# GNN with attention and two GCN layers: sort counted in pairs, row stages as two-buffer pipelines

## The diff under test

In the sort, the running table takes the counts of two tiles at a time: one copy of it on ScalarE serves both, and the rank of the second tile is counted over 256 columns (its own and those of the tile before). The one-hots for counts and degrees are BF16. The column numbers that they are compared with are read from PSUM bank 6. SyncE loads `r_row` ahead of `node_row`, and sends the 128 small loads of `qidx` in the groups 2 to 9, no longer at the end. The three row stages are unrolled pipelines with two buffers; their work is divided anew between the engines, the biases are added by TensorE, the result of the first norm stays in SBUF, and `h` stays in `acc1`, where the aggregation adds to it, so that neither the memset of `acc1` nor the loads of `h` and `x1` are needed. `h1` is stored by the queue of GpSimd, and the result goes directly to the output. The second aggregation takes over what the first prepared.

```diff
-        ohr = [carve(G2 * (6 + i), G2).rearrange("p (t d) -> p t d", t=GT) for i in range(2)]
-        dlo_oh = [carve(G2 * (8 + i), G2).rearrange("p (t d) -> p t d", t=GT) for i in range(2)]
+        ohr = [carve(G2 * 6 + G2 // 2 * i, G2 // 2, BF16).rearrange("p (t d) -> p t d", t=GT) for i in range(2)]
+        dlo_oh = [carve(G2 * 7 + G2 // 2 * i, G2 // 2, BF16).rearrange("p (t d) -> p t d", t=GT) for i in range(2)]
...
-        same = [carve(at + P * i, P) for i in range(2)]
+        same = [carve(at + 2 * P * i, 2 * P) for i in range(2)]
+        at += 4 * P
+        tri2 = carve(at, 2 * P)
+        iota_ps = PS[6][:, 0:P]
         at += 2 * P
         rank = [carve(at + GT * i, GT) for i in range(2)]
         place = carve(at + 2 * GT, GT)
...
+        PR = GT // 2
 
         with nc.Block() as block:
             @block.sync
@@ -611,22 +614,27 @@
                 q5 = nid_row.rearrange("(b j g k q v) -> q k j v b g", j=4, g=4, k=4, q=4, v=2)
                 d5 = qidx[:, 0:NC].rearrange("p (b g) -> p b g", g=4)
 
+                def unit_nodes(r):
+                    q, k, j, v = r // 32, r // 8 % 4, r // 2 % 4, r % 2
+                    sp.dma_start(d5[r:r + 1], q5[q, k, j, v:v + 1], allow_slow_non_contiguous=True).then_inc(s_qx, 16)
+
                 def group(g, b):
 
+                    sp.wait_ge(s_h1, (g - 2) * CH + CH) if not isinstance(g, int) or g >= 2 else None
+                    sp.dma_start(r_b[b], r_row[bass.ds(g * G2, G2)].unsqueeze(0).to_broadcast([P, G2])).then_inc(s_rb[b], 16)
                     sp.wait_ge(s_v3, (g - 2) * KA + KR) if not isinstance(g, int) or g >= 2 else None
                     sp.dma_start(node_b[b], node_row[bass.ds(g * G2, G2)].unsqueeze(0).to_broadcast([P, G2])).then_inc(s_wb[b], 16)
-                    sp.wait_ge(s_h1, (g - 2) * CH + CH) if not isinstance(g, int) or g >= 2 else None
-                    sp.dma_start(r_b[b], r_row[bass.ds(g * G2, G2)].unsqueeze(0).to_broadcast([P, G2])).then_inc(s_rb[b], 16)
                 sp.wait_ge(s_ini, 8)
                 group(0, 0)
                 group(1, 1)
-                with sp.Fori(1, NG // 2) as i:
+                for g in range(2, 10):
+                    group(g, g % 2)
+                    for r in range((g - 2) * 16, (g - 1) * 16):
+                        unit_nodes(r)
+                with sp.Fori(5, NG // 2) as i:
                     group(i * 2, 0)
                     group(i * 2 + 1, 1)
                 group(NG - 1, 0)
-                for r in range(P):
-                    q, k, j, v = r // 32, r // 8 % 4, r // 2 % 4, r % 2
-                    sp.dma_start(d5[r:r + 1], q5[q, k, j, v:v + 1], allow_slow_non_contiguous=True).then_inc(s_qx, 16)
                 sp.wait_ge(s_qx, P * 16)
 
             @block.gpsimd
@@ -661,11 +669,12 @@
 
                 def group(g, i, b, more=True):
                     for t in range(GT):
-                        act.wait_ge(s_ct, g * GT + t + 1)
-                        if t == 0 and (not isinstance(g, int) or g >= 2):
-                            act.wait_ge(s_lk, g - 1)
-                            act.wait_ge(s_dgc, g - 1)
-                        nc.scalar.activation(state[b][:, t, :], PS[0][:, 0:NB], ACT.Copy).then_inc(s_sta, 1)
+                        if t % 2 == 0:
+                            act.wait_ge(s_ct, g * PR + t // 2 + 1)
+                            if t == 0 and (not isinstance(g, int) or g >= 2):
+                                act.wait_ge(s_lk, g - 1)
+                                act.wait_ge(s_dgc, g - 1)
+                            nc.scalar.activation(state[b][:, t // 2, :], PS[0][:, 0:NB], ACT.Copy).then_inc(s_sta, 1)
                         if more:
                             if t % 4 == 0:
                                 spread(g + 1, i + b, 1 - b, t // 4)
@@ -692,6 +701,9 @@
             @block.vector
             def _(dve):
                 si = Steps(dve, s_ini)
+                nc.vector.memset(tri2[:, 0:P], 1.0).then_inc(s_tri, 1)
+                nc.vector.tensor_copy(tri2[:, P:2 * P], tri[:]).then_inc(s_tri, 1)
+                nc.vector.tensor_copy(iota_ps, iota[:, 0:P]).then_inc(s_tri, 1)
                 si.do(nc.vector.tensor_scalar(typ4, dstT, 4.0, None, ALU.mult))
                 si.link(nc.vector.tensor_copy(dig_i, dstT))
                 si.do(nc.vector.tensor_copy(srcI, nodeT))
@@ -703,11 +715,11 @@
 
                 def onehots(g, b):
                     col = bass.ds(g * GT, GT)
-                    ge(dve, s_ct, (g - 1) * GT + 1)
+                    ge(dve, s_ct, (g - 1) * PR + 1)
                     nc.vector.tensor_tensor(ohr[b], rT[:, col].unsqueeze(2).to_broadcast([P, GT, P]),
-                                            iota[:, 0:P].unsqueeze(1).to_broadcast([P, GT, P]), ALU.is_equal).then_inc(s_oh3, 1)
+                                            iota_ps[:, 0:P].unsqueeze(1).to_broadcast([P, GT, P]), ALU.is_equal).then_inc(s_oh3, 1)
                     nc.vector.tensor_tensor(ohb[b], bT[:, col].unsqueeze(2).to_broadcast([P, GT, NB]),
-                                            iota[:, 0:NB].unsqueeze(1).to_broadcast([P, GT, NB]), ALU.is_equal).then_inc(s_oh3, 1)
+                                            iota_ps[:, 0:NB].unsqueeze(1).to_broadcast([P, GT, NB]), ALU.is_equal).then_inc(s_oh3, 1)
 
                 def group(g, i, b, more=True):
                     st = Steps(dve, s_v3, g * KA)
@@ -721,12 +733,14 @@
                             st.need(t - 1)
                         elif later or g == 1:
                             dve.wait_ge(s_v3, g * KA)
-                        st.do(nc.vector.scalar_tensor_tensor(same[t % 2], node_b[b][:, t * P:(t + 1) * P], nodeT[:, bass.ds(g * GT + t, 1)],
-                                                             tri[:], ALU.is_equal, ALU.mult, accum_out=rank[b][:, t:t + 1]))
+                        first = t - t % 2
+                        n = (t + 1 - first) * P
+                        st.do(nc.vector.scalar_tensor_tensor(same[t % 2][:, 0:n], node_b[b][:, first * P:(t + 1) * P], nodeT[:, bass.ds(g * GT + t, 1)],
+                                                             tri2[:, 2 * P - n:], ALU.is_equal, ALU.mult, accum_out=rank[b][:, t:t + 1]))
                     if later:
                         dve.wait_ge(s_dgc, g - 1)
                     nc.vector.tensor_tensor(dhi_oh[b], dhiT[:, col].unsqueeze(2).to_broadcast([P, GT, NB]),
-                                            iota[:, 0:NB].unsqueeze(1).to_broadcast([P, GT, NB]), ALU.is_equal).then_inc(s_dg, 1)
+                                            iota_ps[:, 0:NB].unsqueeze(1).to_broadcast([P, GT, NB]), ALU.is_equal).then_inc(s_dg, 1)
 
                     dve.wait_ge(s_lk, g + 1)
                     for a in range(2):
...
@@ -769,11 +784,14 @@
                     pe.wait_ge(s_lt, g * CH + CH)
                     if not isinstance(g, int) or g >= 2:
                         pe.wait_ge(s_v3, (g - 2) * KA + KR + 1)
-                    for t in range(GT):
-                        pe.wait_ge(s_sta, g * GT + t + 1)
-                        nc.tensor.matmul(PS[0][:, 0:NB], ohr[b][:, t, :], ohb[b][:, t, :], start=False, stop=True, skip_group_check=True).then_inc(s_ct, 1)
-                        last = nc.tensor.matmul(PS[2 + 2 * b + t // 8][:, (t % 8) * NB:(t % 8 + 1) * NB], ohrT[b][:, t * P:(t + 1) * P], state[b][:, t, :],
-                                                start=True, stop=True)
+                    for pr in range(PR):
+                        pe.wait_ge(s_sta, g * PR + pr + 1)
+                        for t in (2 * pr, 2 * pr + 1):
+                            last = nc.tensor.matmul(PS[0][:, 0:NB], ohr[b][:, t, :], ohb[b][:, t, :], start=False, stop=True, skip_group_check=True)
+                        last.then_inc(s_ct, 1)
+                        for t in (2 * pr, 2 * pr + 1):
+                            last = nc.tensor.matmul(PS[2 + 2 * b + t // 8][:, (t % 8) * NB:(t % 8 + 1) * NB], ohrT[b][:, t * P:(t + 1) * P], state[b][:, pr, :],
+                                                    start=True, stop=True)
                     last.then_inc(s_lk, 1)
                     pe.wait_ge(s_dg, g + 1)
                     pe.wait_ge(s_dr3, g * 2 + 2)
...
+        def centre(dve, c, n, z):
+            dve.wait_ge(s_z, n + 1)
+            nc.vector.tensor_reduce(chunk(mean, c, NCH), v3(z), AX.X, ALU.add).then_inc(s_mn, 1)
+            dve.wait_ge(s_mn, n + 1)
+            nc.vector.scalar_tensor_tensor(v3(z), over(mean, c), -1.0 / P, v3(z), ALU.mult, ALU.add).then_inc(s_ctr, 1)
+
+        def squares(act, c, n, z):
+            act.wait_ge(s_ctr, n + 1)
+            ge(act, s_var, n - 1)
+            for k in range(NCH):
+                last = nc.scalar.activation(junk[c % 2][:, k * P:(k + 1) * P], z[:, k * P:(k + 1) * P], ACT.Square,
+                                            accum_out=var[:, c * NCH + k:c * NCH + k + 1])
+            last.then_inc(s_var, 1)
+
```

(243 more changed lines are left out.)

134 lines of the change are left out of this document (17 added, 117 removed).

## The program it belongs to

```python
# layer 0, x [N, 128], 8 heads of 32
Q, K, V = x @ Wq.T + bq, x @ Wk.T + bk, x @ Wv.T + bv   # [N, 8, 32]
scores = einsum('ehd,egd->ehg', Q[src], K[dst]) / sqrt(32)
msg = einsum('ehg,egd->ehd', softmax(scores, -1), V[dst]).reshape(-1, 256)
out_e = (msg + edge_emb[edge_type]) @ Wo.T + bo
x = layernorm(x + segment_sum(out_e, src, N))
# layer 1, two GCN layers; row, col, ew also hold one loop of weight 1 for each node
def gcn(x, W, b):
    h = x @ W.T + b
    dinv = deg(col) ** -0.5
    return segment_sum((dinv[row] * ew * dinv[col])[:, None] * h[row], col, N)
y = sigmoid(gcn(relu(gcn(x, W1, b1)), W2, b2))
out = layernorm(x + y)
```

## Baseline

| what | number |
|---|---|
| median of 3 runs | 10872.23 us |
| profiled execution: its own time, span | 10868.58 us, 10866.8 us |
| TensorE, VectorE, ScalarE, GpSimd busy | 64%, 51%, 40%, 67% |
| sort, from the first scatter | 498 to 2857 us |
| attention | 2908 to 6345 us |
| windows around the three row stages | 6345 to 6526, 8540 to 8689, 10718 to 10867 us |
| gathers of the two aggregations | 3232, mean 950 ns |
| scatters of the sort | 1616, mean 1081 ns |

### One profiled run, no edit

One profiled execution on the slowest core, in us unless ns is written; L12 is line 12 of the kernel. 1 busy time (PEld: TensorE's weight loads), 2 busy tenths in 40 slices (PEclk: granted clock), 3 DMA queues, 4 the chain that ended last, 5 costly groups with the idle time before them and its releaser, 6 DMA issues. The chain is left out here.

```text
span 10866.8 us, 214580 instructions
## 1 busy us (share of the span) xinstructions
PE 6947.6 (64%) x69490; PEld 6166.7 (57%) x69490; DVE 5570.6 (51%) x14471; ACT 4341.1 (40%) x11701; POOL 7274.7 (67%) x7454
## 2 busy tenths in 40 slices
PE   6799999999677877777766643444444334444441
PEld 3599999999667766667655533333333233333331
DVE  7744454444577777777765543333333333333333
ACT  1255655556588888888866620000000000000001
POOL 0177777777777777777765517777777377777773
PEclk7555555555688888988887765555555555555555
DMA  2222222222477777777788842222222212222222
GB/s 88 74 92 87 93 87 91 93 85 93 125 206 206 206 206 206 206 206 206 206 167 151 151 93 54 52 53 52 53 52 53 54 50 52 53 52 53 52 53 71
DMA packets 501652, 1163.31 MB, mean 107 GB/s; under 512 B 180374, under 2 KB 255880, under 8 KB 474762
## 3 DMA queue, kind: packets, MB, share of 16 engines
q0 software_dynamic: 356992, 870.57, 31.6%
q1 hardware_dynamic: 142188, 280.07, 7.3%
q10 hardware_dynamic: 1949, 4.33, 0.1%
HBM read 1114.61 MB, written 46.26 MB: 107 GB/s over the span
## 5 line engine op out<-in xcount | busy, mean ns | idle before, releaser
L1402 POOL DMA_INDIRECT arena<-h_tab,sortbuf x3232 | 3069.7, 950 | 1326.5 <-issue 974.9
L1483 PE MATMUL psum<-arena 128*128 128x128 f32 x6464 | 1669.8, 440 | 2419.6 <-DMA arena<-h_tab,sortbuf 1722.0
L1483 PEld LDWEIGHTS psum<-arena 128*128 128x128 f32 x6464 | 1436.7, 327 | 2652.7 <-issue 2651.3
L638 POOL DMA_INDIRECT recs<-arena x1616 | 1747.2, 1081 | 1033.5 <-DVE arena L749 565.2
L942 ACT ACTIVATE arena<-arena,sortbuf 128x256 f32<-128x256 f32 x4864 | 2002.4, 494 | 539.5 <-PE psum L1131 528.1
L1451 DVE TENSOR_SCALAR arena<-iota,arena,keepbuf 128x128 f32<-128x128 f32 x3232 | 1119.0, 369 | 1658.6 <-PE psum L1483 1246.8
L1119 PE MATMUL psum<-arena 128*128 128x128 f32 x9728 | 1484.5, 316 | 692.2 <-DVE arena L1023 486.4
L1119 PEld LDWEIGHTS psum<-arena 128*128 128x128 f32 x9728 | 1386.6, 226 | 834.0 <-issue 624.0
L1412 ACT ACTIVATE sortbuf<-keepbuf 128x8 int32 x404 | 84.1, 208 | 3967.7 <-PE psum L1483 3946.4
L922 POOL DMA_INDIRECT sortbuf<-kv_tab,sortbuf x1216 | 1153.7, 949 | 408.4 <-issue 347.4
L774 PE MATMUL psum<-arena 128*128 128x49 f32 x3232 | 1069.8, 431 | 52.3 <-ACT arena L668 52.3
(11 more groups left out here) (256 smaller groups left out, 8909.2 us busy)
## 6 DMA issues: line engine op xcount, KB each, us to landing
arena<-node_row SPq DMA_DIRECT2D x101, 1024.0 KB, 4.7
arena<-r_row SPq DMA_DIRECT2D x101, 1024.0 KB
arena<-h_tab,sortbuf POOLq DMA_INDIRECT x3232, 2.5
recs<-arena POOLq DMA_INDIRECT x1616
sortbuf<-kv_tab,sortbuf POOLq DMA_INDIRECT x1216
keepbuf<-kv_tab,sortbuf POOLq DMA_INDIRECT x912
kv_tab<-arena SPq DMA_DIRECT2D x49, 256.0 KB, 2.0
q_tab<-arena SPq DMA_DIRECT2D x49, 128.0 KB, 1.9
```

The costliest lines, as they stand in the source:

```text
L638: nc.gpsimd.indirect_dma_start(recs, bass.IndirectOffsetOnAxis(ap=addr[b][:, t:t + 1], axis=0), rec[b][:, t:t + 1], None).then_inc(s_sc[b] ...
L1402: nc.gpsimd.indirect_dma_start(rows_in[t], None, h_tab[layer], bass.IndirectOffsetOnAxis(ap=idx[u][:, t % GE:t % GE + 1], axis=0)).then_in ...
L1483: nc.tensor.matmul(PS[t // GE][:, 0:P], ohw[t % 4], rows_in[t], start=t % GE == 0, stop=t % GE == GE - 1).then_inc(s_mm, 1)
```

## Timing with the edit

The kernel now needs 4.6% less time.

The changed kernel takes 10376.49 us, the median of 4 runs (10365.05 to 10379.61), where the kernel before, run beside it, takes 10873.77 us. The ratio is 0.9542, with a 95% interval of 0.9527 to 0.9556: 497 us less.

The account below looks back on a forecast made before the run. TensorE was taken to bound the sort at 23.4 us a group, with GpSimd next. Sort 280, tail 10, row stages 185 and memsets 18 sum to 493 us off, so 10380 us, range 10310 to 10500.

Parts of the forecast that it names:

- The sort, the main cause: Sort: TensorE bounds it at 23.4 us a group; relieved, GpSimd's scatters allow 20.6; about 280 us off.
- the tail: End of the sort: the 128 small loads move out of it, 10 us more off.
- this case: Sort: GpSimd remains blocked by VectorE's one-hots, a group at 22.2 us; the kernel then takes 10540 us.
- What relieves TensorE: Sort: BF16 one-hots and one state copy for two tiles bring TensorE under 16 us a group.
- The row stages: Three row stages, taking 181, 149 and 149 us: as pipelines, 65, 50 and 70 us off.
- the step: Row stages as pipelines: the bias products on TensorE and the squares on ScalarE set the new pace.
- The memsets: Ahead of the two aggregations: each memset blocks a gather, longest 10.2 us, median 0.94; 18 us off.
- The strongest way to a slower kernel: Attention: granted clock, 0.87 before, stays at the sort's 0.50; about 11400 us; any slower result was given 0.02.

## Review

### Why the prediction was right

The forecast was 10380 us, with a range of 10310 to 10500; measured were 10376.49. The sort came out as forecast, and in its mechanism. That the sum is right to within 4 us is luck in part: the three row stages miss their shares by 18 us down and by 13 and 21 up. The terms, one by one:

**The sort, the main cause: right, and in its mechanism.** The forecast had TensorE bounding the sort at 23.4 us a group of 16 tiles before, and GpSimd's scatters after, at 20.6 with VectorE's one-hots no longer in their way: 280 us off and 10 from the tail. The traces show 20.8 us a group and 268 us off, 7 of them in the tail, and a kernel with all of the change except the sort took 10658.9 us beside 10877.0, which leaves the sort about 277 of the 497 us. Two parts of the change are needed together. With the column numbers back in SBUF, one scatter a group took 2.95 us and one 1.68, and the changed kernel lost 224 us; the forecast had put this case at 10540 us, 160 more than its 10380, since it counted one blocked scatter a group (22.2 us) where two made it 23.1. With the column numbers in PSUM and nothing else changed, the kernel before took 10887.2 us beside 10885.1: the scatters were no longer blocked, but TensorE still needed 23.4 us a group and GpSimd waited instead. TensorE's relief (BF16 one-hots and counts in pairs) without the PSUM operand gives 23.1 us a group, the operand without the relief 23.4, both 20.8. The Trainium skill (SBUF — State Buffer, "Who interferes with whom") says that a VectorE instruction with two SBUF inputs contends with a GpSimd instruction that reads SBUF; the 2.95 us beside a comparison of 2.29 us, and 0.96 us with one of its operands in PSUM, agree.

**What relieves TensorE: credited to BF16 and pairs together; either is nearly enough.** The forecast had both bring TensorE under 16 us a group; its busy time fell to 9.6. With FP32 one-hots and pairs the kernel took 10413.4 us beside 10885.1, at 21.0 us a group with TensorE full, and its sort was 20 us longer than the changed one. With BF16 and single tiles it took 10380.8 us, at 20.6, with a sort 17 us shorter. GpSimd's 20.2 us (16 scatters of 1.26) is a floor under all of them, so the pairs buy nothing beside BF16; they make VectorE's ranks longer (415 ns, 345 before).

**The row stages: the sum nearly right, 185 us forecast and 201 measured; the parts were off.** Forecast were 65, 50 and 70 us, measured 47, 63 and 91. The forecast had the bias products on TensorE and the squares on ScalarE set the new pace of these pipelines.

For the second stage this holds for TensorE. In four chunks in a row it has no idle time, and the bias products (L1290) are 14.86 of the 34.62 us; all of TensorE first, then these alone:

```profile
8241.35:8275.97 34.62, 34.62 (x102) 22.08 (x101) 9.24 (x17) 6.46 (x21) 0.00 (x0) 0.50 0.18 53
8241.35:8275.97 34.62, 14.86 (x16) 3.98 (x16) 0.50 0.18 53
```

A chunk takes 8.65 us here at a granted clock of 0.50, the lower of its two levels. So this stage hangs on the clock: in the six traces that have its code it took 52.9 to 67.3 us, at mean clocks of 0.73 to 0.53, where it took 124.1 before. Its 63 us could as well have been 57 or 71.

In the first stage the step failed. There an order of work set the pace: VectorE took its next step only after it had scaled the products of two chunks back, TensorE began those only after transposes that waited for VectorE's own norm, and VectorE stood 9.01 us of each 14.65 us chunk. With that one order turned round, TensorE's products ahead of the transposes, a chunk took 9.8 us and the stage 87.3 us instead of 111.4.

In the last stage ScalarE sets the pace, with sigmoids (2.14 us) as much as with squares (2.0) in each chunk of 4.1 us. The stage gained more than the estimate; no run takes it apart, but the trace of the kernel before shows what went away. VectorE waited seven times for the loads of `h` and `x1`, and a second copy to the output began 12.4 us before the end:

```profile
DVE sortbuf L1289 <- DMA sortbuf<-x_tab: 49.0, 7, 7.4
10854.35 0.67 SPq L1328 DMA_DIRECT2D out<-outpad  x1
```

ScalarE's 14 table loads there, of 1.28 us each, cost nothing: each was followed by a wait for VectorE of 4.5 us or more, as here.

```profile
10734.22 1.28 ACT L1261 ACT_TABLE_LOAD   x1
10740.13 0.30 ACT L1261 ACTIVATE stat<-stat,eps_c 128x7 f32<-128x7 f32 x1 [4.63 <-DVE stat L1305]
```

**The memsets: 18 us forecast, 16 measured, half of it for another reason.** The forecast had both memsets ahead of the aggregations block a gather for over 9 us. Only the first aggregation of the kernel before has such a gather, though the one ahead of it, beside the same memset, took 0.95 us. In the second, the same memset of 10.62 us, from 8688.97 us on, left the gathers alone; the 2.48 us below comes after it, beside VectorE instructions over 1616 columns with two SBUF inputs. GpSimd's timeline of the kernel before:

```profile
6526.73 0.95 POOL L1402 DMA_INDIRECT arena<-h_tab,sortbuf  x1 [0.30 <-issue]
6527.98 10.20 POOL L1402 DMA_INDIRECT arena<-h_tab,sortbuf  x1 [0.30 <-issue]
...
8689.90 0.94 POOL L1402 DMA_INDIRECT arena<-h_tab,sortbuf  x1 [0.30 <-issue]
...
8698.63 0.94 POOL L1402 DMA_INDIRECT arena<-h_tab,sortbuf  x1 [0.30 <-issue]
...
8703.63 2.48 POOL L1402 DMA_INDIRECT arena<-h_tab,sortbuf  x1 [0.30 <-issue]
...
8719.40 0.94 POOL L1402 DMA_INDIRECT arena<-h_tab,sortbuf  x1 [6.50 <-ACT sortbuf L1412]
```

The first aggregation gained 8.7 us, and GpSimd's busy time in it fell by 8.8 (1538.96 to 1530.16 us): that is the blocked gather, as forecast. The second gained 7.2 us, but its busy time fell by only 0.9; what went is the wait of 6.50 us in the last line. Before, the first weighted one-hot came 25.2 us after the first gather, while sixteen gathers fill the buffers in 20 us, so GpSimd stood; after the change it comes at 8.8 us and there is no such wait. The Trainium skill (SBUF — State Buffer, "Who interferes with whom") says that a VectorE instruction with at most one SBUF input, outside the modes with two ports, does not contend with GpSimd; the second memset agrees, and what kept the gather of 10.20 us beside the first is open.

**The strongest way to a slower kernel did not come.** The forecast gave a small chance to attention staying at the sort's granted clock of 0.50. It stayed at 0.86 as before, although TensorE was half idle in the sort, and attention took 3495.8 us against 3498.2.

### What to carry to other kernels

A stage bound by one engine hides what delays the next one: read the second engine's floor and the waits on its own path before the first is relieved. Here the operand's place alone was worth nothing in the sort, TensorE's relief alone 42 us, both together 268. Relieve the first engine only as far as that floor; here either of two reliefs was nearly enough. In a software pipeline, write down for each engine what its next instruction in order waits for: where that is work which can only start after a result that the engine itself gives in the same step, it stands for as long as that work takes, and two buffers do not help.

### What was unexpected of the hardware

- FP32 products in pairs ran at 1.71 us for two tiles (counts and lookups), single ones at 0.97 us for each tile, with the same instructions: 1.94 us for two. Why wasn't looked into.
- Short VectorE instructions with two SBUF inputs (ranks of 0.34 to 0.47 us) stretch scatters only from 0.96 to between 1.02 and 1.07 us, three or four in a group; with a long one of 2.29 us beside it, a scatter took 2.95 to 2.98.
- One gather of the kernel before took 10.20 us, while none did beside the same memset of the second aggregation. The difference seen in VectorE's order is that a tensor_scalar from SBUF to SBUF stands behind the first memset and a reduction behind the second. That this instruction kept GpSimd out while it waited is argued, not shown; it was not tried.

```profile
6525.88 10.62 DVE L1417 MEMSET arena<- 128x12672 f32 x1 [6.11 <-issue]
6536.41 0.96 DVE L1420 TENSOR_SCALAR keepbuf<-keepbuf 128x1664 f32<-128x1664 f32 x1
```
